# Second attention layer issued in pairs of slots

**Profile.** One profiled execution on the slowest core, in us unless ns is written; L12 is line 12 of the kernel. 1 busy time (PEld: TensorE's weight loads), 2 busy tenths in 40 slices (PEclk: granted clock), 3 DMA queues, 4 the chain that ended last, 5 costly groups with the idle time before them and its releaser, 6 DMA issues.

```text
span 1221.4 us, 20006 instructions
## 1 busy us (share of the span) xinstructions
PE 1134.9 (93%) x7168; PEld 564.6 (46%) x7168; DVE 846.3 (69%) x1828; ACT 792.5 (65%) x1772; POOL 104.8 (9%) x171
## 2 busy tenths in 40 slices
PE   4799999998798899999999999999999999998975
PEld 2334343444354354544544564434454456554633
DVE  4888989856553477766666777866657676896753
ACT  3277767776645676777577757776757775776530
POOL 6110110112121000000000000000000000000000
PEclk9999999999988999999999999999999999999998
DMA  3412130213200000000000000000000000000000
GB/s 100 98 40 55 56 100 22 75 35 87 75 17 2 1 2 1 1 1 1 1 1 1 2 1 1 1 1 10 1 1 1 1 1 1 1 2 1 10 0 18
DMA packets 17481, 25.10 MB, mean 21 GB/s; under 512 B 5352, under 2 KB 9448, under 8 KB 17000
## 3 DMA queue, kind: packets, MB, share of 16 engines
q1 hardware_dynamic: 15912, 22.00, 7.0%
q0 software_dynamic: 1472, 1.82, 0.5%
HBM read 7.72 MB, written 1.05 MB: 7 GB/s over the span
## 4 chain that ended last, share of the span: by engine, by line
PE 80%; DVE 9%; ACT 5%; issue 3%; POOL 1%; DMA 1%; SPq 1%; DVEq 0%; ACTq 0%; POOLq 0%
PE ps_a L951 14%; PE ps_o L995 10%; PE ps_g L748 8%; PE ps_b L965 8%; PE ps_o L929 6%; PE ps_o L999 4%; PE ps_g L870 3%; PE ps_b L891 3%; PE ps_a L908 3%; PE ps_g L758 3%; PE ps_g L781 3%; PE ps_g L848 3%; PE ps_b L974 2%; DVE neg L1331 2%; PE ps_a L891 2%
## 5 line engine op out<-in xcount | busy, mean ns | idle before, releaser
L1107 ACT ACTIVATE p_t<-ps_b 128x512 f32<-128x512 f32 x320 | 177.6, 598 | 158.8 <-PE ps_b L965 106.9
L1062 ACT ACTIVATE p_t<-ps_a 128x512 f32<-128x512 f32 (+1 forms) x384 | 207.6, 593 | 103.2 <-PE ps_a L908 100.4
L1342 DVE TENSOR_REDUCE neg_max<-ps_a 128x2 f32<-128x1024 f32 (+1 forms) x192 | 207.1, 1079 | 54.5 <-PE ps_a L951 52.4
L951 PE MATMUL ps_a<-k,q 64*128 64x512 f32 (+1 forms) x1024 | 196.8, 480 | 2.6 <-ACT p L1086 2.6
L1086 ACT ACTIVATE p<-ps_a,neg_max 128x512 f32<-128x512 f32 x256 | 173.8, 690 | 6.8 <-DVE neg_max L1342 6.7
L995 PE MATMUL ps_o<-p_t,v 128*64 128x512 f32 x512 | 138.1, 618 | 0.0
L965 PEld LDWEIGHTS ps_b<-ident_r,p_r 128*128 128x128 f32 x1024 | 94.8, 141 | 93.5 <-issue 61.6
L951 PEld LDWEIGHTS ps_a<-k,q 64*128 64x128 f32 x1024 | 75.9, 186 | 119.0 <-issue 101.6
L748 PE MATMUL ps_g<-h_t,w 128*128 128x512 f32 x216 | 122.5, 649 | 4.6 <-DVE q_parts L1285 2.8
L1331 DVE TENSOR_REDUCE neg<-ps_b 128x1 f32<-128x512 f32 x171 | 112.2, 684 | 10.3 <-PE ps_b L891 9.5
L1353 DVE TENSOR_SCALAR p<-p,r_sum 128x512 f32<-128x512 f32 x256 | 116.1, 496 | 4.6
(11 more groups left out here) (125 smaller groups left out, 1445.2 us busy)
## 6 DMA issues: line engine op xcount, KB each, us to landing
q<-q_parts SPq DMA_DIRECT2D x128, 64.0 KB, 2.1
k<-k_parts SPq DMA_DIRECT2D x64, 64.0 KB, 2.0
w<-wimg_dram SPq DMA_DIRECT2D x2, 1024.0 KB, 5.3
k<-k_parts SPq DMA_DIRECT2D x64, 19.2 KB, 1.8
w<-wimg_dram SPq DMA_DIRECT2D x1, 1088.0 KB, 5.5
xs<-x_dram POOLq DMA_DIRECT2D x4, 256.0 KB, 4.2
out_dram<-xs SPq DMA_DIRECT2D x4, 256.0 KB, 2.2
w<-wimg_dram SPq DMA_DIRECT2D x1, 960.0 KB, 5.3
```

The lines of the kernel that those rows point to most:

```text
L951: last = pe.matmul(ps_a[:, 2 * (n % 2) + e, nk * pp:nk * pp + nk], q1[64 * e:64 * e + 64, par, pp, 128 * i:128 * i + 128], k1[64 * e:64 * ...
L1062: act.activation(p_t[0:kn, m % NPT, 2 * pp + e, :], ps_a[0:kn, n % 3, :], ACT.Exp).then_inc(exp0_done[e], 1)
L1107: act.activation(p_t[:, 2 * par + half, :, cols], ps_b[:, half, :].rearrange("k (n q) -> k n q", n=4), ACT.Copy).then_inc(pt_copied, 1)
L1342: dve.tensor_reduce(neg_max[:, n % NR, :, 0:np_], ps_a[:, banks, 0:np_ * nk].rearrange("q e (p k) -> q e p k", p=np_), AX.X, ALU.max, nega ...
```

**Old kernel.**

- time, median of 3: 1231.19 us (1229.87 to 1234.25)
- profiled execution: 1223.19 us, span 1221.4 us
- TensorE matmul busy: 1134.9 us (93%)
- VectorE busy: 846.3 us (69%)
- ScalarE busy: 792.5 us (65%)
- stretch 430 to 560 us: TensorE, VectorE, ScalarE: 127.68, 92.51, 95.64 us busy
- own-sequence exponentials, L1086: x256, mean 690 ns
- context exponentials, L1089: x256, mean 398 ns
- slots between 430 and 681 us (L1342): 64, mostly own-sequence
- stretch 681 to 740 us, mostly context slots: TensorE, VectorE, ScalarE: 59.00, 47.64, 37.48 us busy

**Computes.**

```python
# block 0: 16 heads of 8
x = x + mha(ln1(x), ln1(x))          # own sequence, 512 keys
x = x + mha(ln2(x), context)         # context, 154 keys
x = x + gelu(ln3(x) @ w1.T + b1) @ w2.T + b2
# block 1: 16 heads of 64
x = attn(ln1(x), ln1(x)) @ Wo1 + bo1 + x
x = attn(ln2(x), context) @ Wo2 + bo2 + x
a, gate = split(ln3(x) @ Wp + bp)
x = a * gelu(gate) @ Wf + bf + x
```

**Patch.** From the second layer's start on, every engine goes two slots at a time. TensorE: scores of g and g+1, job 2g, values of two tiles of keys, job 2g+1, transposes of slot g-2, job 2g+2, transposes of slot g-1, job 2g+3. ScalarE: exponentials of g and g+1 with the evictions of 2g and 2g+1 between and behind, then the two slots' copies. VectorE: both maxima, then both normalisations. The timetable moves the q, k, v products of a unit to odd positions and lets other jobs only into positions 2, 6 and 7 of each 8 in own-sequence runs, or the even ones in context runs; a late run is delayed by 2 slots instead of 1.

```diff
-LAG_E, LAG_N, LAG_T, LAG_C = 1, 2, 3, 3
+LAG_T = 2
 def values_from(r, s):
-    return START[r] + QT * (s + 1) + LAG_C
+    return START[r] + QT * (s + 1) + LAG_T
...
             for u in range(units(r)):
-                x = 2 * (start[r] + QT * u)
+                x = 2 * (start[r] + QT * u) + 1
...
+        def free(x):
+            if start[FIRST_1] - 4 <= x // 2 < start[FIRST_1]:
+                return x % 2 == 1
+            for r in start:
+                if 0 <= x // 2 - start[r] < QT * units(r):
+                    k = (x - 2 * start[r]) % 8
+                    return k in (2, 6, 7) if is_own(r) else k % 2 == 0
+            return True
...
-        delays[late] += 1
+        delays[late] += 2
...
 # TensorE
-            for g in range(LAST):
+            for g in range(START[FIRST_1]):
...
-                if slot_at(g):
-                    scores(*slot_at(g))
-                if slot_at(g - LAG_T):
-                    r, _, _, n = slot_at(g - LAG_T)
-                    prob_transposes(r, n)
...
-                if values_at(g):
-                    values(*values_at(g))
                 for job in jobs_at(2 * g + 1):
                     product(job)
+            for g in range(START[FIRST_1], LAST, 2):
+                for slot in (g, g + 1):
+                    wait_weights(pe, slot)
+                    if slot_at(slot):
+                        scores(*slot_at(slot))
+                for job in jobs_at(2 * g):
+                    product(job)
+                for slot in (g, g + 1):
+                    for r, g4, kt, half in values0_at(slot):
+                        values0(r, g4, kt, half)
+                    if values_at(slot):
+                        values(*values_at(slot))
+                for i in range(2):
+                    for job in jobs_at(2 * g + 1 + i):
+                        product(job)
+                    if slot_at(g + i - LAG_T):
+                        r, _, _, n = slot_at(g + i - LAG_T)
+                        prob_transposes(r, n)
+                for job in jobs_at(2 * g + 3):
+                    product(job)
...
 # ScalarE
-                if slot_at(g - LAG_E):
-                    exps(*slot_at(g - LAG_E))
-                if slot_at(g - LAG_C):
-                    copy_transposed(*slot_at(g - LAG_C))
...
+                for i in range(2):
+                    if slot_at(g + i):
+                        exps(*slot_at(g + i))
+                    evict(2 * g + i)
+                for i in range(2):
+                    if slot_at(g + i - LAG_T):
+                        copy_transposed(*slot_at(g + i - LAG_T))
+                    evict(2 * g + 2 + i)
...
 # VectorE
-                if slot_at(g - LAG_N):
-                    r, _, _, n = slot_at(g - LAG_N)
-                    normalise(r, n)
-                if slot_at(g):
-                    r, _, _, n = slot_at(g)
-                    maxima(r, n)
...
+                for i in range(2):
+                    wait_weights(dve, g + i)
+                    if slot_at(g + i):
+                        r, _, _, n = slot_at(g + i)
+                        maxima(r, n)
+                    if i == 0:
+                        evict(2 * g)
+                if copy_at(g + 1):
+                    copy_outputs(*copy_at(g + 1))
+                for i in range(2):
+                    if slot_at(g + i):
+                        r, _, _, n = slot_at(g + i)
+                        normalise(r, n)
+                    evict(2 * g + 1 + i)
+                    norms(g + i)
+                evict(2 * g + 3)
```

More of the change, by code:

```diff
@@ L144, in first_layer, with place @@
         spans = []
-        def place(at, job, step=2, odd=0):
-            x = 2 * at + odd
-            while x in jobs0:
+        def place(at, job, step=2, seam=None):
+            x = 2 * at
+            while x in jobs0 or seam and x >= 2 * seam and (x - 2 * seam) % 8 not in (2, 6, 7):
                 x += step
@@ L168, in first_layer @@
             step = 2 if is_own(r) else 1
-            late = (2, 1) if r == FIRST_1 - 1 else (step, 0)
             old = t0[r - 2] + steps0(r - 2) if r >= 2 else 0
@@ L177, in first_layer @@
             place(max(first + 1, old + 7), ("v", r, 0), step)
+            late = (1, t0[r] + steps0(r) + 1) if r == FIRST_1 - 1 else (step,)
             if r == 0:
@@ L213, in second_layer @@
             if not is_own(r):
-                jobs[2 * (start[r] + 7) + 1] = ("x", r)
+                jobs[2 * (start[r] + 6)] = ("x", r)
             for u in range(units(r)):
-                x = 2 * (start[r] + QT * u)
+                x = 2 * (start[r] + QT * u) + 1
                 for job in (first_jobs(u + 1) if u + 1 < units(r) else []) + [("v", r, u)]:
@@ L223, in second_layer @@
         end = start[r] + QT * units(r)
+        def free(x):
[6 more added lines that the diff above has]
+            return True
         def place(at, job):
             x = 2 * at
-            while x in jobs or (start[FIRST_1] - 4 <= x // 2 < end and x % 2 == 0):
+            while x in jobs or not free(x):
                 x += 1
@@ L275, in second_layer @@
             n = PHASE_OF[a]
-            at = start[r] + QT * (units(r) + 1) + LAG_C + 1
+            at = start[r] + QT * (units(r) + 1) + LAG_T - 1
             for t in range(QT if is_own(r) else 1):
@@ L397, in copy_at @@
     for r in range(FIRST_1, len(RUNS)):
-        u, rest = divmod(g - values_from(r, 1), QT)
-        if rest == 0 and 0 <= u < units(r) and (is_own(r) or u == units(r) - 1):
+        u, rest = divmod(g - values_from(r, 0), QT)
+        if rest == QT - 1 and 0 <= u < units(r) and (is_own(r) or u == units(r) - 1):
             return r, u
@@ L1184, in _ @@
                     act.activation(hidden[:], hidden[:], ACT.Gelu).then_inc(gelu_done, 1)
+            evict(2 * START[FIRST_1] - 1)
+            for g in range(START[FIRST_1], LAST, 2):
+                for slot in (g, g + 1):
+                    wait_weights(act, slot)
+                    if sums_ready_at(slot):
+                        copy_values0(*sums_ready_at(slot))
+                for i in range(2):
[6 more added lines that the diff above has]
+                    evict(2 * g + 2 + i)
+                    for n, q in events_at(GELUS, g + i):
+                        wait_taken(act, ("gate", n, q, 3))
+                        act.activation(hidden[:], hidden[:], ACT.Gelu).then_inc(gelu_done, 1)
         @block.vector
@@ L1373, in evict, with copy_outputs, norms @@
                         take(job)
+            def copy_outputs(r, u):
+                dve.wait_ge(o_filled, unit_index(r, u) + 1)
+                n = own_outputs(r, u)
+                if is_own(r):
+                    if n >= NO:
+                        reader = [x for x in range(FIRST_1, r) if is_own(x)][(n - NO) // PAIRS]
+                        wait_filled(dve, ("y", reader, QT - 1))
+                    dve.tensor_copy(o_t[:, n % NO, :], ps_o[:]).then_inc(o_copied, 1)
+                else:
+                    before = [x for x in range(FIRST_1, r) if not is_own(x)]
+                    if before:
+                        wait_filled(dve, ("y", before[-1], 0))
+                    dve.tensor_copy(y_t[:], ps_o[:]).then_inc(o_copied, 1)
+            def norms(g):
+                for n, q in events_at(NORMS, g - 2):
+                    norm_apply(n, q)
+                for n, q in events_at(NORMS, g - 1):
+                    norm_variance(n, q)
+                for n, q in events_at(NORMS, g):
+                    norm_stats(n, q)
             dve.memset(zero[:], 0.0).then_inc(zero_done, 1)
@@ L1388, in _ @@
                     dve.tensor_scalar(W("bq1"), W("bq1"), HD[0] ** -0.5, None, ALU.mult).then_inc(scale_done, 1)
[L1389 to L1404, removed]
                 evict(2 * g - 1)
@@ L1407, in _ @@
                     maxima0(*maxima_at(g))
-                if slot_at(g - LAG_N):
-                    r, _, _, n = slot_at(g - LAG_N)
-                    normalise(r, n)
-                if slot_at(g):
-                    r, _, _, n = slot_at(g)
-                    maxima(r, n)
-                evict(2 * g)
[L1415 to L1420, removed]
+                evict(2 * g)
+                norms(g)
+            evict(2 * START[FIRST_1] - 1)
+            for g in range(START[FIRST_1], LAST, 2):
+                for i in range(2):
[14 more added lines that the diff above has]
+                evict(2 * g + 3)
 def kernel(**inputs):
```

**Effect.** The edit cost 6.4% of the run time.

The changed kernel takes 1310.16 us (median of 5 runs, 1300.02 to 1313.54) against 1231.19 us before. The ratio is 1.0642, with a 95% interval of 1.0599 to 1.0686: 6.4% slower. The profiled execution of after is the shortest of the five (1300.02 us, span 1298.2 us); the other four, 6 to 14 us longer, had a granted clock of 0.947 to 0.954 instead of its 0.959.

What follows compares the result with a forecast made beforehand. TensorE was taken to bound the second layer, with the change closing a loop through ScalarE; near 30 us lost in own slots less about 20 us in context slots gave plus 10 us, 1241 us, range 1205 to 1272 us.

Steps and rivals of the forecast that it cites:

- The loop in own-sequence runs: Second layer: both slots' exponentials, an eviction, then copies gate the second transposes; four own slots take 15.9 us against 14.4.
- The context runs: Second layer, context slots: loop 6.7 us a pair against 7.3 with extra jobs; 32 pairs give back about 20 us.
- The clock: TensorE in the second layer: the prediction has no clock term and forecasts no loss from it.
- The fewer changes of tiling: TensorE, second layer: four fewer per own pair, two per context pair, 0.13 to 0.2 us each, some 50 us less.
- Where the extra jobs hide: Own-sequence slots: extra jobs hide partly in the new wait; with about 1.25 per four slots, 16.6 us against 15.7.

**Why the prediction missed.**

The prediction said slower, and named a loop, but gave 1241 us and at most 1272 us where 1310 us were measured. The main cause is that TensorE now waits: 88.5 us of the second layer against 10.6 us before, and with these waits its clock is at half for 68.3 us instead of 3.4 us. With each of ScalarE's exponentials and copies cut to 128 columns, the changed kernel took 1257.9 us and the kernel before 1229.0 us, so about 52 of the 79 us run through ScalarE's exponentials and copies, their clock included; the remaining 29 us come with waits of 60 us for evictions, norms, gelu and copies that stay with short exponentials. Which of those weighs most was not separated.

The forecast was plus 30 us in the own-sequence runs and minus 20 us in the context runs, plus 10 us in all. With the clock taken off it was plus 25 us and plus 23 us, and the clock came on top with 32 us; the parts make up the 79 us measured, within rounding. So two steps failed: the price of the context runs' loop, and the clock, which was put at nothing.

- *The loop in own-sequence runs* (exponentials of both slots, an eviction, the copies, then the second transposes) was said to take 15.9 us for four slots without extra jobs against 14.4 before. It took 15.3 against 14.35. With extra jobs, in the one own-sequence run at full clock throughout, four slots took 16.4 us against 15.6, where 16.6 against 15.7 was said. The loop is there as described. That the sum came so near is in part luck: the loop was priced 0.5 us too dear, and the hiding of the extra jobs, in the last point, too generously.
- *The context runs* were to give back 20 us. They lost 38 us: the four took 276.1 us instead of 238.0, 15 us of it the clock, so 23 us in waits and work. This step failed. It took the loop as ScalarE's work alone, with 6.7 us a pair against 7.3 before. A pair took 8.6 us on average (8.1 with the clock taken off) against 7.4. In a pair with two q products ScalarE is idle for 0.96 us and waits for a q product that TensorE reaches only behind the scores, two tiles of values and a tail; then TensorE waits 1.06 us for eviction and copies. Two engines in turn add up: this pair and the next, at full clock and without extra jobs, take 14.3 us, where the same four slots took 12.8 before.
- *The clock* was in no term. It stayed at full speed in nearly all of the second layer before, and the prediction treated 0.5 to 1 us of wait a pair as nothing but that wait. Half of the extra 65 us at half clock is 32 us. The first two own-sequence runs differ in it: the one with 20.5 us at half clock went from 131.0 to 148.9 us, with 19.2 us idle instead of 4.8, and the one with none from 125.0 to 131.0 us, with 9.8 us idle instead of none. That waits bring it without the new order of matmuls was shown by doing each of ScalarE's own-sequence copies twice in the kernel before: 51.6 us idle, 23.9 us at half clock. Whether the new order adds to it stays open. The Trainium skill, "TensorE: Matmul & The Clock Gate", Part 1, says that throttled is the default, and activity releases it; the traces agree, as half clock grew with idle time. By the Terms of that page in the Trainium skill the cost is half of the time at half rate. The busy time left after taking that off is 704 to 707 us in the changed kernel and its four variants, so the trace agrees; it is 737 to 742 us in the kernel before and its two.
- *The fewer changes of tiling* were to save some 50 us of matmul time, a saving that stood beside the forecast sum and not in it. They saved about 31 us. The mechanism was right, its price too high: 286 changes fell away, counted by the sizes in the matmul records of the second layer (550 before, 264 after), where 320 were expected, and 31 us over 286 is 0.11 us each instead of 0.13 to 0.2. In an own pair with v three changes fell away for 0.28 us, 0.09 us each. The 0.19 us that the prediction read from rows is that of one kind of change, from 128-row jobs to 64-row scores. The Trainium skill, "TensorEngine Tiling (Array Packing)", Key Properties, says that a change of tiling mode drains the engine; the trace agrees, at about 0.1 us a change. That saving was real, and waits and clock together (78 and 32 us) cost over three times as much.
- *Where the extra jobs hide*: beyond four slots without them, the extra jobs of the own-sequence run at full clock cost 1.3 us for four slots in the old order and 1.0 us in the new, where 1.3 and 0.7 were said. They are absorbed, but less than forecast: a gate product alone in its pair adds 0.65 us where each of two added 1.05 before. It breaks as soon as the order moves: with the eviction put behind the copies a pair with a gate product took 9.90 instead of 8.79 us.

**What to carry to other kernels.**

Before reordering a saturated engine in larger blocks, follow each single buffer through a block: every bank that is used twice in it (here the transposes' and the jobs') puts another engine's work between two of the saturated engine's own steps. Add the links of such a chain over all engines, not one engine's share. And price a wait on TensorE above its length: in these runs each microsecond of idle time added to the second layer came, on average, with 0.5 to 0.8 us at half clock, half of which is lost as well.

**What the runs showed of the hardware.**

- Short waits of TensorE can lower the granted clock too. One half-clock stretch of the changed kernel began inside a wait of 4.5 us, but those at 692.9 and 1030.8 us began 1 us after a wait of 1.2 us, TensorE's only wait in the 15 us before (13.7 of them busy). A wait of 1.2 us at 621.1 us was not followed by one, nor were the waits of 0.75 to 0.8 us in the pairs from 606 to 685 us, where the clock stayed at full speed.
- A change between 64-row, 128 x 64 and 128 x 128 tilings costs about 0.1 us in this mix: 0.09 us from a pair with three changes fewer, 0.11 us from 31 us over 286 changes.
- The eviction of a full bank that is named as 0.6 us costs about 0.5 us between two ScalarE instructions, as the starts at 643.95 and 644.43 show.
